# A four-layer graph network on one core: first two rounds reordered, the negated mean in the accumulating form, and identity products in TensorE's waits

**Trace summary.** The page is one execution under the profiler, slowest core; times in us unless marked ns, Lnnn a source line. Parts: engine busy times, 40 slices in busy tenths (PEclk is TensorE's granted clock), DMA queues, the critical chain, the costliest instruction groups (busy, mean ns, idle before and its releaser), DMA issues.

```text
span 1439.5 us, 33470 instructions
## 1 busy us (share of the span) xinstructions
PE 1381.0 (96%) x8924; PEld 1246.3 (87%) x8924; DVE 1286.3 (89%) x5197; ACT 1056.8 (73%) x2345; POOL 948.3 (66%) x974
## 2 busy tenths in 40 slices
PE   7499999999999999999999999999999999999985
PEld 5378998998998899999889899989989988989975
DVE  6669999999999999999999999999999999999883
ACT  4267788777778777777877777887777788777764
POOL 4466666677666667666667766666776666676533
PEclk9699999999999999999999999999999999999997
DMA  4001011011111011111101111110111110111001
GB/s 125 30 16 38 23 52 48 28 45 51 37 51 51 29 44 44 51 36 51 51 22 44 51 49 39 51 43 30 44 51 36 51 51 22 44 50 36 30 31 51
DMA packets 75382, 62.14 MB, mean 43 GB/s; under 512 B 3013, under 2 KB 70985, under 8 KB 75338
## 3 DMA queue, kind: packets, MB, share of 16 engines
q1 hardware_dynamic: 75338, 61.63, 13.5%
HBM read 36.45 MB, written 16.78 MB: 37 GB/s over the span
## 4 chain that ended last, share of the span: by engine, by line
PE 69%; DVE 19%; issue 6%; POOL 3%; ACT 1%; DVEq 0%; POOLq 0%; DMA 0%; ACTq 0%
PE ps L357 30%; PE ps L342 19%; PE ps L361 15%; DVE stats L1316 4%; DVE z L1455 3%; PE ps L418 2%; DVE prod L1499 2%; POOL rs L1038 2%; PE ps L463 2%; DVE x L1462 2%; DVE zb L1428 1%; DVE h L1328 1%; DVE mv L1321 1%; DVE nmean L1335 1%; POOL var_e L1036 1%
## 5 line engine op out<-in xcount | busy, mean ns | idle before, releaser
L1096 POOL TENSOR_TENSOR x3n<-p,x 128x512 f32<-128x512 f32 x64 | 82.3, 1286 | 255.7 <-ACT p L851 255.7
L1058 POOL TENSOR_TENSOR hT_lo<-hT,hT_hi 128x512 fp32r<-128x512 f32 x126 | 161.1, 1301 | 73.1 <-ACT hT L793 42.2
L1038 POOL TENSOR_TENSOR rs<-var_e,neg_half 128x4 f32<-128x4 f32 x160 | 165.0, 1031 | 23.7
L772 ACT ACTIVATE p<-ps,rs 128x256 f32<-128x256 f32 (+1 forms) x256 | 136.1, 595 | 28.0 <-DVE sij L1416 27.7
L357 PE MATMUL ps<-wl_hi,h2T_hi 128*128 128x512 f32 (+1 forms) x512 | 148.8, 372 | 0.9 <-DVE x L1462 0.8
L342 PE MATMUL ps<-p,alT 128*128 128x256 f32 (+1 forms) x512 | 147.1, 386 | 0.5 <-DVE p L1440 0.5
L357 PE MATMUL ps<-wl_lo,h2T_hi 128*128 128x512 f32 (+1 forms) x512 | 132.3, 340 | 0.0
L361 PE MATMUL ps<-wl_hi,h2T_lo 128*128 128x512 f32 (+1 forms) x512 | 132.1, 339 | 0.0
L1316 DVE BATCH_NORM_STATS2 stats<-x 128x6 f32<-128x256 f32 x256 | 108.7, 425 | 5.9 <-issue 0.2
L869 ACT ACTIVATE h3T_hi<-ps 128x512 fp32r<-128x512 f32 x64 | 38.3, 598 | 89.4 <-PE ps L463 86.9
L793 ACT ACTIVATE hT_hi<-ps,cols_sb 128x512 fp32r<-128x512 f32 x128 | 87.4, 683 | 21.6 <-PE ps L361 21.6
(11 more groups left out here) (186 smaller groups left out, 4622.6 us busy)
## 6 DMA issues: line engine op xcount, KB each, us to landing
x_in<-in_x SPq DMA_DIRECT2D x32, 512.0 KB, 3.4
out_x<-x SPq DMA_DIRECT2D x32, 512.0 KB, 3.2
adj_f<-in_adjT SPq DMA_DIRECT2D x32, 256.0 KB, 2.7
adj_m<-in_adjT SPq DMA_DIRECT2D x32, 256.0 KB, 2.8
adj_l<-adj_m SPq DMA_DIRECT2D x32, 256.0 KB, 2.3
vqk<-in_l_wk SPq DMA_DIRECT2D x3, 256.0 KB, 4.8
x<-in_w1T SPq DMA_DIRECT2D x1, 512.0 KB, 6.0
x<-in_w2T SPq DMA_DIRECT2D x1, 512.0 KB, 6.9
```

The source lines that it names most:

```text
L772: return act.activation(dst, src, ACT.Copy, scale=scale)
L1038: pool.tensor_tensor(rs[:, layer, :], var_e[:, layer, :], neg_half[:], ALU.pow).then_inc(done, G)
L1058: pool.tensor_tensor(hTs[1][:, hc, :], hT[:, hc, :], hTs[0][:, hc, :], ALU.subtract).then_inc(S["hT_lo"], 1)
L1096: pool.tensor_tensor(x3n[:, s], p0[:, s], x2[:, s], ALU.add).then_inc(S["x3_ready"], 2)
```

**Starting point.**

| what | value |
|---|---|
| median of 3 executions (lowest to highest) | 1443.7 us (1441.32 to 1443.85) |
| profiled execution: its own time, span | 1441.33 us, 1439.5 us |
| TensorE busy | 1381.0 us (96%) |
| VectorE, ScalarE, GpSimd busy | 89%, 73%, 66% |
| TensorE busy in 0 to 100 us, by stretches of 5 us | 0.00 3.17 3.88 3.25 5.00 4.49 5.00 3.43 4.12 1.38 1.07 2.68 3.75 0.00 4.87 4.89 4.71 5.00 5.00 4.69 |
| granted TensorE clock in 45 to 75 us, by stretches of 5 us | 0.65 0.50 0.83 0.51 0.50 0.62 |
| granted TensorE clock in the rest of the first 150 us | 1.00 |
| chain of waits, whole span | PE 69%, DVE 19%, issue 6%, POOL 3%, ACT 1% |

**Task.**

```python
h = relu(layernorm(x)); x = x + L0(h, adj)   # hypergraph convolution, twice, layer norm between, plus h
h = relu(layernorm(x)); x = x + L1(h, adj)   # graph attention: softmax over adj > 0.5, elu
h = relu(layernorm(x)); x = x + L2(h, adj)   # weighted attention, three powers of the transition matrix
h = relu(layernorm(x)); x = x + L3(h, adj)   # w * (x Wv), w = softmax(sum(q k^T * adj))
```

**Patch.** The lists of the two first rounds are put in another order on four engines, one bank is exchanged (1 for 6), two kinds of VectorE instruction get a sum output that nobody reads, two waits are added that the new order needs, and TensorE gets 34 products of the identity with itself, into a bank that nobody reads them from. Only the negated mean (`spread_about`) is changed in all 32 rounds.

```diff
 def third_rows(r):
-    ... spread(ps[:, 1, ...], att_cols[:, c, k:k + 1])
+    ... spread(ps[:, 6, ...], att_cols[:, c, k:k + 1])      # va_rows reads bank 6 too
 def front_b1(r):
     wait(pe, S["p10_copied"], r.mid(G))
     wait(pe, S["vqk_copied"], r.late(1))
+    if not r.steady and r.i == 0:
+        wait(pe, S["deg_ready"], r.next(G))

 TensorE opening(r):
     front_sums(r, 3)
+    third_rows(r)
     first_weights(r)
     front_c2(r, 0) ... front_c2(r, 3)
-    third_rows(r)
     next_s(r, 0)
     next_s(r, 1)
     second_rows(r)
+    filler(5, 12)
+    front_b1(r)
     next_d(r)
-    front_b1(r)
+    filler(5, 5)
     next_y(r, 0)
     next_y(r, 1)
+    filler(5, 6)
     front_mix(r, 0)
     front_mix(r, 1)
 TensorE first(r):
+    filler(5, 7)
     next_s(r, 0)
     next_s(r, 1)
+    filler(5, 2)
     next_d(r)
+    filler(5, 2)
     next_y(r, 0)
     next_y(r, 1)
+def filler(b, n):
+    for _ in range(n):
+        pe.matmul(ps[:, b, 0:P], ident[:], ident[:], start=True, stop=True)

 ScalarE opening(r):
     copy_u(r, 2)
+    copy_u(r, 3)
     square(r, 0)
-    copy_u(r, 3)
     square(r, 1)
     ...
     norm_x(r, 0)
     norm_x(r, 1)
-    copy_yT(r, 0)
     leaky_part(r, 0)
     leaky_part(r, 1)
     softmax(r, 0)
     softmax(r, 1)
+    copy_yT(r, 0)
+    copy_yT(r, 1)
     copy_h1T(r, 0)
     copy_h1T(r, 1)
-    copy_yT(r, 1)

 GpSimd add_xb(r, b):
+    if b == 0:
+        wait(pool, S["res0_ready"], r.front(2))
 GpSimd body(r):
-    if past.has_front:
+    if past.has_front and (r.steady or past.i != 0):
         front_scale1(past)
 GpSimd opening(r):
     front_scale0(r)
-    l1_low()
     next_scale(r)
     shift_x(r)
+    l1_low()
     add_xb(r, 0)
+    add_xb(r, 1)
+    front_scale1(r)
     wide_lows()
-    add_xb(r, 1)

 VectorE first_scale():
-    dve.tensor_scalar(w2c[:, c, :], raw_w2[:, c, :], cols_sb[:, 1, c:c + 1], None, ALU.mult)
+    dve.tensor_scalar(w2c[:, c, :], raw_w2[:, c, :], cols_sb[:, 1, c:c + 1], None, ALU.mult, ALU.add,
+                      accum_out=unread[:, 5, c:c + 1])
 VectorE spread_about(layer, src, b, value, st, ag, done):
-    dve.tensor_scalar(nmean[:, layer, gs], mv[:, layer, gs, 0], -1.0, None, ALU.mult)
+    dve.tensor_scalar(nmean[:, layer, gs], mv[:, layer, gs, 0], -1.0, None, ALU.mult, ALU.add,
+                      accum_out=unread[:, layer, b:b + 1])
 VectorE opening(r):
     front_variance(r)
+    va_rows()
     first_bias()
     ...
     front_ln1(r, 1)
-    next_degrees(r)
-    va_rows()
     front_dots(r, 0)
     front_dots(r, 1)
     front_columns(r)
-    next_gt(r)
+    next_degrees(r)
     front_logits(r, 0)
     front_logits(r, 1)
+    next_gt(r)
     ...
     front_weights(r, 1)
+    y_low(r, 0)
+    y_low(r, 1)
     front_low(r, 0)
     front_low(r, 1)
     second_dots()
-    y_low(r, 0)
-    y_low(r, 1)
 VectorE first(r):
     next_penalty(r)
-    first_scale()
     y_low(r, 0)
     y_low(r, 1)
+    first_scale()
```

More of the change, by code:

```diff
@@ L393, in third_rows @@
                     for c in range(KC):
-                        last = spread(ps[:, 1, (k * KC + c) * P:(k * KC + c + 1) * P], att_cols[:, c, k:k + 1])
+                        last = spread(ps[:, 6, (k * KC + c) * P:(k * KC + c + 1) * P], att_cols[:, c, k:k + 1])
                 last.then_inc(S["va_spread"], 1)
@@ L1232, in first_scale @@
                     dve.tensor_scalar(w2c[:, c, :], raw_w2[:, c, :], cols_sb[:, 1, c:c + 1], None,
-                                      ALU.mult).then_inc(S["w2_scaled"], 1)
+                                      ALU.mult, ALU.add, accum_out=unread[:, 5, c:c + 1]).then_inc(S["w2_scaled"], 1)
             def w1_parts():
@@ L1282, in va_rows @@
                 dve.wait_ge(S["va_spread"], 1)
-                dve.tensor_copy(va[:], ps[:, 1, :]).then_inc(S["l1_cols"], 1)
+                dve.tensor_copy(va[:], ps[:, 6, :]).then_inc(S["l1_cols"], 1)
                 dve.wait_ge(S["l1_cols"], 1)
@@ L1334, in spread_about @@
                 dve.wait_ge(ag, value(2 * b + 2))
-                dve.tensor_scalar(nmean[:, layer, gs], mv[:, layer, gs, 0], -1.0, None, ALU.mult).then_inc(done, 2)
+                dve.tensor_scalar(nmean[:, layer, gs], mv[:, layer, gs, 0], -1.0, None, ALU.mult, ALU.add,
+                                  accum_out=unread[:, layer, b:b + 1]).then_inc(done, 2)
             def next_count(r):
```

**Effect.** The edit saved 1.7% of the run time.

The changed kernel took 1418.42 us, the median of 3 executions (1416.80 to 1418.48), against 1443.7 us before: ratio 0.9826, 95% interval 0.9804 to 0.9849. A later measurement of the same kernel, beside the experiments, gave 1414.91 us and 0.9807 (0.9793 to 0.9820). The profiled execution took 1416.8 us, its span is 1414.9 us.

A forecast was written before the change was run, and what follows sets the result against it. The prediction took small-step chains on other engines to bound the first 85 us, and TensorE itself, with one short stall a round, the steady rounds. 1443.7 - 15 (start) - 7 (steady) = 1421.7 us; forecast 1422, range 1413 to 1431.

The forecast's parts named there:

- The negated mean held by GpSimd: Steady rounds: the negated mean of two columns took 0.95 us, ending with GpSimd's product; at 0.25 us it frees 0.6 us.
- 0.34 us to gain: Degree spread in each steady round: 0.78 us for work taking 0.44 unstalled; about 27 rounds make 9 us, counted as 7.
- The rest of the 0.6 us freed on VectorE: Steady rounds: what the 0.6 us freed on the chain leaves beyond the degree spread's 0.34 us turns into slack.
- The start: First rounds: reordered lists, a new form of the scalings and identity products together take 15 us off.
- The weights' part: Start: low part of yT goes ahead of the second weight matrix's scaling, which held VectorE 4.16 us; 5 us off.
- the logits of round 0 and ScalarE's leaky part behind them: Round 0: logits waited 4.3 us for the columns; work moved ahead and the leaky part no longer behind a copy, 5 us.
- the attention dots moved behind the low part of yT: Round 1 began 5.5 us late, yT's low part behind the dots; these must still run on VectorE, so 4 us.
- The identity products: Start: they should keep the clock up where 0.50 was granted; mostly inside the other terms, 1 us more.
- TensorE mostly waits in the first 85 us: First 85 us: TensorE mostly waits on chains of small steps on VectorE, ScalarE and GpSimd.

**Why the prediction came out right, and which steps of it missed.**

The forecast was 1422 us (1413 to 1431), faster; measured were 1418.4 and, again, 1414.9 us. The main cause of the outcome is two gains of equal size that add. The negated mean (minus the mean that a layer norm subtracts, two columns at a time, one for each of two graphs) in the form that also writes a sum out, the accumulating form, gives 0.54 us in each of 27 rounds, 14.6 us in the trace. The other edits, which act in the first two rounds, give 14.8 us: with them alone the kernel took 1428.6 us, against 1443.4 before. Together they would make 29.4 us, and about that was measured in two kernels where the product whose delay is told below was not held in round 1: 29.7 us (1413.1 against 1442.8) with one wait added to GpSimd's list, 29.4 us (1413.4) with the plain form going first.

**The negated mean held by GpSimd: right in mechanism, half the size.** The prediction said that the plain form, 0.95 us for two columns, was held until GpSimd's product of 1.28 us ended. That was shown: before the change 30 of the 64 negated means took 0.86 to 0.97 us, each ending 0.02 to 0.03 us behind GpSimd's product, and 32 took 0.17 or 0.24; all 64 took 0.154 to 0.158 us in the other form, and with the plain form kept and GpSimd's product made to wait until it was done, it took 0.17 us and the kernel 1413.4 us. The Trainium skill says the same in "SBUF — State Buffer", section "Who interferes with whom": a plain scalar operation of VectorE can take the port pair that it shares with GpSimd, when its operands allow it, and the form that also writes out its accumulator does not; the traces agree with 0.17 to 0.97 us in the plain form and 0.155 in the other.

The term of the sum that was mis-sized is the steady one, "0.34 us to gain" a round, counted as 7 us. It looked at one stall of TensorE, before the products that spread the degrees, and that vanished (0.32 us). The rest of the 0.6 us freed on VectorE was called slack. It was not: the same VectorE list holds the low part of h3T (layer 3's transposed input), which releases TensorE's fourth alT product (a product of layer 2). In the whole kernel TensorE's weight loads waited 9.3 us for this low part, in 29 rounds, before the change, and 0.5 us, once, after it. In one round before the change, the low part ended at 613.15 us and the third and fourth alT products (two instructions each) took 1.23 us from 612.68. After, it ended at 597.11, earlier against their start, and they took 1.03. The rows before:

```profile
612.47 0.68 DVE L1220 SCALAR_TENSOR_TENSOR h3T_lo<-ps,h3T_hi 128x512 fp32r<-128x512 f32 x1
...
612.68 1.23 PE L342 MATMUL ps<-p,alT 128*128 128x257 f32 x4
```

After:

```profile
596.44 0.67 DVE L1235 SCALAR_TENSOR_TENSOR h3T_lo<-ps,h3T_hi 128x512 fp32r<-128x512 f32 x1
...
596.90 1.03 PE L342 MATMUL ps<-p,alT 128*128 128x257 f32 x4
```

From its sums of squares to the degree spread a round now takes 12.18 us instead of 12.50, and 0.22 us less from there to the next sums, 0.2 of it in these two products: together the 0.54 us.

**The start: 15 us predicted, 15.1 found at the start of round 1, 13.3 of it without the other form of the mean.** The prediction gave all 15 us to the new order, the new form of the scalings and the identity products. With the plain mean put back, the lead at round 1 was 13.3 us: in the new order one plain mean of round 0 took 1.11 us, and the granted clock read 0.66 in one stretch of 5 us behind the first elu. With the kernel's old order that other form gained 0.1 us in round 0. So 1.8 of the 15.1 us came with both together, and the sum was met in part by luck. No run takes the terms of the start apart; what follows goes by landmarks in the two traces. The weights' part was counted as 5 us and gave 3.9 (first sums of squares 35.58 to 31.65 us; the four scalings of the second weight matrix, which took 4.16 us, now take 1.69; how much of that is the order and how much the form was not tried); the logits of round 0 and ScalarE's leaky part behind them 5 us and gave 5.7 (leaky part from 57.34 to 47.69, less the 3.9); the attention dots moved behind the low part of yT 4 us and gave 5.5 (first elu from 74.96 to 59.84). The prediction's reading that TensorE mostly waits in the first 85 us says too much: it was busy in 55.7 of them before the change, and in 8.9 of the 25 us from 45 to 70.

**The identity products: 1 us predicted, nothing found.** These are the products of the identity with itself, meant to keep the clock up. Without them the kernel took 1414.7 us, with them 1414.9 in its second measurement, and round 1's sums began at 75.97 and 75.93 us. They did lift the clock (0.92 instead of 0.50 in 45 to 50 us), but the products that ran at half speed without them (3.66 us instead of 2.05) ended when the softmax weights, which TensorE needs next, were ready, and the products behind began 0.06 us later than with them. Nor did the first large product need them, 0.72 us without and 0.73 with them.

**What no step foresaw: 5 us given back in rounds 1 and 2** (3.0 in the second measurement). The accumulating form ends with a read of the sum, and the dots behind it begin 0.11 us after the mean's start instead of 0.08; the mean itself begins 0.02 us later behind the moments that it reads. From the same moments on, a small VectorE product of round 1 (128x8, it makes the attention columns wh, called the column product here) now begins after 3.37 us instead of 3.31, and GpSimd's residual sum after 3.35 instead of 3.34. So the product fell behind the sum instead of ahead of it: 0.02 us early and 0.17 us long before, 0.02 us late and 1.27 us long after. The same section of the Trainium skill says that a product of VectorE with both inputs in SBUF is blocked by a GpSimd operation that reads SBUF and came first; these two starts agree. TensorE waited 1.1 us longer and its granted clock then fell to 0.50. With GpSimd's sum held back in round 1 alone, the product took 0.17 us, the clock stayed at 1.00 and round 1 took 40.8 us instead of 45.2. In round 2 the product was held as well (1.29 us in the changed kernel), with the clock at 1.00. All eight traces of this case, round 1 from sums to sums:

| kernel | column product, us | at half clock in round 1, us | round 1, us |
|---|---|---|---|
| before | 0.17 | 0 | 40.68 |
| new order, plain mean | 0.17 | 0 | 40.35 |
| changed, GpSimd's sum held back in round 1 | 0.17 | 0 | 40.83 |
| changed, plain mean ahead of GpSimd's mask product | 0.17 | 3.4 | 41.78 |
| changed, without identity products | 1.27 | 3.4 | 43.14 |
| changed, second measurement | 1.27 | 3.4 | 43.16 |
| changed, first measurement | 1.27 | 10.2 | 45.23 |
| before, with the accumulating mean | 1.26 | 10.3 | 44.98 |

With 3.4 us at half clock in both, the held product costs some 1.4 us (43.15 less 41.78), as far as two kernels with different lists can be compared; 6.8 us more at half clock cost 2.1. A held product is not needed for the clock to fall: it did for 3.4 us with the plain mean ahead of GpSimd's product. Why the stretch is sometimes 3.4 and sometimes 10.2 us long stays open. So the forecast hit partly by luck, as two misses had opposite signs: 7.6 us of gain missed in the steady rounds, 5 us of loss not seen. The two kernels without the held product in round 1 took 1413.1 and 1413.4 us, at the lower end of the range.

**What to carry to other kernels.**

A tiny instruction that takes five times its usual time in half its executions may be held by another engine: lay its end beside the ends of GpSimd's operations before anything else, and then either use a form that isn't held or let it go first. When a chain gets shorter by 0.6 us, follow all that hangs behind it in the same list, since it may feed a second stall; here that one was worth 0.2 us of the 0.54 in each round. And check pairs of a VectorE and a GpSimd operation that start within a few hundredths of a microsecond: any edit ahead of them can flip who goes first.

**What the runs showed of the hardware that was not expected.**

- A VectorE product of 128x8 took 0.17 us where it started 0.02 us ahead of GpSimd's residual sum and 1.27 us where it started 0.02 us behind.
- An instruction as small as 128x2 was held until the GpSimd product beside it ended: 0.86 to 0.97 us against 0.17.
- The length of a half-clock stretch differs between runs of one kernel: 10.2 and 3.4 us in round 1 of the changed kernel. The same happens at the start, where the first list of work is the same: the first large product (two instructions) took 0.73 us in both runs of the changed kernel and 1.22 us in the one with GpSimd's sum held back in round 1, whose lists are the same up to there. The Trainium skill, "TensorE: Matmul & The Clock Gate", section "What's actually happening", says that the number of slow products at a kernel's start varies from run to run; these runs agree, and show the same in the middle of a kernel.
- A clock raised from 0.50 to 0.92 in 45 to 50 us by products that nobody reads was worth nothing here: 1414.41 to 1415.46 us with them, 1414.09 to 1414.78 without.
